# A small MLP between two attention stages: four blocks joined into one that works batch by batch

## The edit

The three functions become one, `mlp_and_turn`, in one block. The first moments open it. Per batch, the centring moves from DVE's `tensor_scalar` to ACT's `Identity` with scale and bias; the output's moments are taken by DVE right after the sum; ACT takes their square root, normalises the output tiles (again `Identity` with scale and bias) and takes the turned tiles into `XT`; TensorE turns the output of batch n-3 at the end of slot n. `o_ps` has two banks, so the second product of batch b waits for the sum of batch b-2 and no longer for that of b-1. The order within ACT's and TensorE's slots is new. In the diff, removed bodies that the listing above shows are left out.

```diff
--- before.py
+++ after.py
@@ -133,20 +133,14 @@
         if debug == "A":
             store_tokens(nc, a, Z)
             return
-        mean = sb("mean", [P, NT])
-        inv_dev = sb("inv_dev", [P, NT])
         XT = sb("XT", [P, B, S])
         VAR = sb("VAR", [P, B, S])
         layer_w = layer_weights(nc, a, ctx)
         layer_w["ident"] = mlp_w["ident"]
-        token_moments(nc, a, stats, mean, inv_dev, 1e-6, "m2_")
-        attention_mlp(nc, a, X, Z, mean, inv_dev, stats, mlp_w,
-                      layer_w["table_loads"] + layer_w["attention_loads"](0))
+        mlp_and_turn(nc, a, X, Z, stats, mlp_w, layer_w["table_loads"] + layer_w["attention_loads"](0), XT)
         if debug == "M":
             store_tokens(nc, a, X)
             return
-        token_moments(nc, a, stats, mean, inv_dev, 1e-5, "m3_")
-        turn_tokens(nc, a, X, mean, inv_dev, XT)
         for layer in range(DEPTH):
             taken = []
 
@@ -880,39 +874,9 @@
         nc.release_semaphore(s)
 
 
...
+def mlp_and_turn(nc, a, X, Z, stats, weights, next_loads, XT):
 
     MC = MLP // P
     with ExitStack() as ctx:
@@ -926,31 +890,43 @@
             return a["semaphores"].enter_context(nc.semaphore("mlp_" + name))
 
         ident, w1, w2, b1, ln2, b2_rows = (weights[x] for x in ("ident", "w1", "w2", "b1", "ln2", "b2_rows"))
+        eps_in, eps_out = sb("eps_in", [P, 1]), sb("eps_out", [P, 1])
+        moments = sb("moments", [P, NT, 2])
+        dev, inv_dev, minus_mean = sb("dev", [P, NT]), sb("inv_dev", [P, NT]), sb("minus_mean", [P, NT])
         y = sb("y", [P, 2, TPB, D])
         yT = sb("yT", [P, 2, S])
         hid = sb("hid", [P, 2, MC, S])
         base = sb("base", [P, 2, TPB, D])
+        out_stats = sb("out_stats", [P, 2, TPB, 6])
+        out_moments = sb("out_moments", [P, 2, TPB, 2])
+        out_dev = sb("out_dev", [P, 2, TPB])
+        out_inv = sb("out_inv", [P, 2, TPB])
+        out_shift = sb("out_shift", [P, 2, TPB])
+        w = sb("w", [P, 2, TPB, D])
         t_ps = ps("t_ps", [P, S])
         h_ps = ps("h_ps", [P, MC, S])
-        o_ps = ps("o_ps", [P, S])
+        o_ps = ps("o_ps", [P, 2, S])
+        turn_ps = ps("turn_ps", [P, S])
         loaded = sem("loaded")
...
+        moments_done, dev_done, inv_done, shift_done = sem("moments"), sem("dev"), sem("inv"), sem("shift")
+        y_made, turned, yT_made = sem("y_made"), sem("turned"), sem("yT_made")
+        h_filled, h_made = sem("h_filled"), sem("h_made")
+        o_filled, added = sem("o_filled"), sem("added")
+        base_half, base_made = sem("base_half"), sem("base_made")
+        out_stats_done, out_moments_done = sem("out_stats"), sem("out_moments")
+        out_dev_done, out_inv_done, out_shift_done = sem("out_dev"), sem("out_inv"), sem("out_shift")
+        w_made, out_turned, XT_made = sem("w_made"), sem("out_turned"), sem("XT_made")
         block = ctx.enter_context(nc.Block())
 
         def tiles(buf, b):
-            first = b * TPB
-            return buf[:, bass.ds(first, TPB), :]
+            return buf[:, b * TPB:(b + 1) * TPB, :]
+        def batch_or_none(b):
+            return b if 0 <= b < B else None
 
         def run(eng, slot):
-            over(slot, B + 2)
+            for n in range(-1, B + 3):
+                slot(n)
 
         @block.sync
         def _(sp):
@@ -961,167 +937,182 @@
 
         @block.vector
         def _(dve):
-            def centre(b):
+            nc.vector.memset(eps_in[:], 1e-6)
+            nc.vector.memset(eps_out[:], 1e-5)
+            for t in range(NT):
+                nc.vector.bn_aggr(moments[:, t, :], stats[:, t, :]).then_inc(moments_done, 1)
+            dve.wait_ge(dev_done, 1)
+            nc.vector.reciprocal(inv_dev[:], dev[:]).then_inc(inv_done, 1)
+            dve.wait_ge(inv_done, 1)
+            nc.vector.scalar_tensor_tensor(out=minus_mean[:], in0=moments[:, :, 0], scalar=-1.0, in1=inv_dev[:],
+                                           op0=ALU.mult, op1=ALU.mult).then_inc(shift_done, 1)
+            def slot(n):
+                b = batch_or_none(n - 2)
+                if b is None:
+                    return
+                par = b % 2
+                dve.wait_ge(o_filled, b + 1)
+                dve.wait_ge(base_made, b + 1)
+                nc.vector.tensor_tensor(tiles(X, b), o_ps[:, par].rearrange("p (t d) -> p t d", d=D),
+                                        base[:, par], ALU.add).then_inc(added, 1)
+                dve.wait_ge(added, b + 1)
+                for t in range(TPB):
+                    nc.vector.bn_stats(out_stats[:, par, t], X[:, b * TPB + t, :]).then_inc(out_stats_done, 1)
+                dve.wait_ge(out_stats_done, (b + 1) * TPB)
                 if b - 1 > 0:
-                    dve.wait_ge(turned, b - 1)
+                    dve.wait_ge(out_dev_done, b - 1)
                 for t in range(TPB):
...
+                    nc.vector.bn_aggr(out_moments[:, par, t], out_stats[:, par, t]).then_inc(out_moments_done, 1)
+                dve.wait_ge(out_dev_done, b + 1)
+                if b - 1 > 0:
+                    dve.wait_ge(w_made, b - 1)
+                nc.vector.reciprocal(out_inv[:, par], out_dev[:, par]).then_inc(out_inv_done, 1)
+                dve.wait_ge(out_inv_done, b + 1)
+                nc.vector.scalar_tensor_tensor(out=out_shift[:, par], in0=out_moments[:, par, :, 0], scalar=-1.0,
+                                               in1=out_inv[:, par], op0=ALU.mult, op1=ALU.mult
+                                               ).then_inc(out_shift_done, 1)
+            run(dve, slot)
 
         @block.gpsimd
         def _(pool):
             def slot(n):
...
+                b = batch_or_none(n - 1)
+                if b is None:
+                    return
+                if b - 1 > 0:
+                    pool.wait_ge(added, b - 1)
+                nc.gpsimd.tensor_tensor(base[:, b % 2], tiles(X, b), tiles(Z, b), ALU.add).then_inc(base_half, 1)
+                pool.wait_ge(base_half, b + 1)
+                nc.gpsimd.tensor_tensor(base[:, b % 2], base[:, b % 2],
+                                        b2_rows[:].unsqueeze(1).to_broadcast([P, TPB, D]),
+                                        ALU.add).then_inc(base_made, 1)
 
             run(pool, slot)
 
         @block.scalar
         def _(act):
+            act.wait_ge(moments_done, NT)
+            nc.scalar.activation(dev[:], moments[:, :, 1], ACT.Sqrt, bias=eps_in[:]).then_inc(dev_done, 1)
+            act.wait_ge(shift_done, 1)
+            def centre(b):
+                if b - 1 > 0:
+                    act.wait_ge(turned, b - 1)
+                for t in range(TPB):
+                    T = b * TPB + t
+                    ins = nc.scalar.activation(y[:, b % 2, t, :], Z[:, T, :], ACT.Identity,
+                                               bias=minus_mean[:, T:T + 1], scale=inv_dev[:, T:T + 1])
+                ins.then_inc(y_made, 1)
+            def take_yT(b):
+                act.wait_ge(turned, b + 1)
+                if b - 1 > 0:
+                    act.wait_ge(h_filled, MC * (b - 1))
+                nc.scalar.activation(yT[:, b % 2, :], t_ps[:], ACT.Identity, bias=ln2[:, 1:2],
+                                     scale=ln2[:, 0:1]).then_inc(yT_made, 1)
+            def hidden(b, c):
+                act.wait_ge(h_filled, MC * b + c + 1)
+                if b - 1 > 0:
+                    act.wait_ge(o_filled, b - 1)
+                nc.scalar.activation(hid[:, b % 2, c, :], h_ps[:, c, :], ACT.Relu,
+                                     bias=b1[:, c:c + 1]).then_inc(h_made, 1)
+            def deviation(b):
+                act.wait_ge(out_moments_done, (b + 1) * TPB)
+                if b - 1 > 0:
+                    act.wait_ge(out_inv_done, b - 1)
+                nc.scalar.activation(out_dev[:, b % 2], out_moments[:, b % 2, :, 1], ACT.Sqrt,
+                                     bias=eps_out[:]).then_inc(out_dev_done, 1)
+            def normalise(b):
+                act.wait_ge(out_shift_done, b + 1)
+                if b - 1 > 0:
+                    act.wait_ge(out_turned, b - 1)
+                for t in range(TPB):
+                    ins = nc.scalar.activation(w[:, b % 2, t, :], X[:, b * TPB + t, :], ACT.Identity,
+                                               bias=out_shift[:, b % 2, t:t + 1], scale=out_inv[:, b % 2, t:t + 1])
+                ins.then_inc(w_made, 1)
+            def take_turned(b):
+                act.wait_ge(out_turned, b + 1)
+                nc.scalar.activation(XT[:, b, :], turn_ps[:], ACT.Copy).then_inc(XT_made, 1)
+            centre(0)
             def slot(n):
...
+                this, done, turn = batch_or_none(n), batch_or_none(n - 2), batch_or_none(n - 3)
+                if batch_or_none(n + 1) is not None:
+                    take_yT(n + 1)
+                if this is not None:
+                    hidden(this, 0)
+                if done is not None:
+                    deviation(done)
```

(97 more changed lines are left out.)

## What the kernel has to compute

```python
x = L0_attn_inputs                                   # (8, 512, 128) f32
x = x + attn_ref(_layernorm(x))                      # first residual block
x = x + ffn_ref(_layernorm(x, eps=1e-05))            # second residual block, DEPTH = 2 layers

# end of attn_ref, "inputs" being the layer-normed x it was given:
x = attn_out + inputs
y = _layernorm(x, ln2_g, ln2_b)                      # eps 1e-06, with gain and bias
y = relu(einsum('bsd,dm->bsm', y, W1) + b1)          # 128 -> 512
y = einsum('bsm,md->bsd', y, W2) + b2                # 512 -> 128
return x + y

# ffn_ref then runs, per layer: shift_token, q k v, local attention over windows of 64,
# and a gated (gelu) feed-forward, each with its residual.
```

## Baseline

| what | value |
|---|---|
| time, median of 3 runs | 1599.19 us (1599.14 to 1600.25) |
| the profiled execution | 1601.15 us, span 1599.4 us |
| first moments of all tiles | from 622.0 us of the span |
| MLP, first turn to last sum | from 630.6 us to 726.6 us |
| second moments, then the turn to columns | from 727.8 us to 741.9 us |
| first table load of the local attention | at 742.2 us |
| one turn of four tiles on TensorE near full clock (at 638.9 and 740.6 us) | 0.60 to 0.66 us |
| taking a turned batch into `XT` on ACT | 598 ns |
| ACT table loads from 620 to 742 us | one, 1.28 us, ahead of the first of the two square roots |
| POOL's two additions for `base` of a batch (at 660.5 and 661.9 us) | 1.29 + 1.26 us |
| mean granted TensorE clock, 642 to 727 us | 0.86 of full |

### Its profile

How to read it: one execution, slowest core, us unless ns; L and a number is a source line. 1 busy time by engine, 2 the same in 40 slices (tenths; PEclk the granted TensorE clock), 3 DMA queues, 4 the chain that set the end, 5 groups by cost and what they waited for, 6 DMA issues and landing times. The chain is left out here.

```text
span 1599.4 us, 26941 instructions
## 1 busy us (share of the span) xinstructions
PE 1303.0 (81%) x9092; PEld 610.4 (38%) x9156; DVE 1178.1 (74%) x2033; ACT 1009.1 (63%) x2284; POOL 787.2 (49%) x957
## 2 busy tenths in 40 slices
PE   3489989989989785785799999877968999998596
PEld 1122222322222122453455555542325555555243
DVE  5778888888888663325788888858648888888493
ACT  3246766666666564233789998844248899888422
POOL 4566666767666201112767776710057677665000
PEclk9579999999999998887999999988979999999698
DMA  3523333333333201000111111101011111110001
GB/s 101 99 56 59 72 60 74 60 71 63 62 65 60 47 1 52 1 1 22 31 25 28 28 25 25 28 1 43 0 37 25 25 31 24 25 25 18 0 0 55
DMA packets 161404, 60.94 MB, mean 38 GB/s; under 512 B 139722, under 2 KB 153076, under 8 KB 161268
## 3 DMA queue, kind: packets, MB, share of 16 engines
q1 hardware_dynamic: 161268, 59.22, 17.6%
HBM read 8.73 MB, written 2.10 MB: 7 GB/s over the span
## 5 line engine op out<-in xcount | busy, mean ns | idle before, releaser
L639 DVE TENSOR_REDUCE row_max<-max_ps 128x2 f32<-128x1024 f32 x256 | 312.8, 1222 | 71.0 <-PE max_ps L451 69.6
L691 ACT ACTIVATE prob<-scores_ps 128x1024 f32<-128x1024 f32 x256 | 262.2, 1024 | 148.2 <-PE scores_ps L431 144.7
L1677 POOL TENSOR_TENSOR la_turned<-la_raw,lw_rot 128x1024 f32<-128x1024 f32 x64 | 150.7, 2354 | 287.0 <-ACT la_raw L1569 154.4
L1558 ACT ACTIVATE la_s<-la_s,la_bias,la_inv 128x128 f32<-128x128 f32 x512 | 223.0, 440 | 7.7 <-DVE la_bias L1471 7.4
L1314 PE MATMUL la_ring<-lw_wqkv,la_hT 128*128 128x512 f32 x384 | 203.9, 642 | 24.9 <-ACT la_hT L1553 13.4
L431 PE MATMUL scores_ps<-stack 128*128 128x512 f16 x512 | 155.8, 386 | 41.8 <-ACT prob L691 41.1
L1683 POOL TENSOR_TENSOR la_turned<-la_turned,la_swapped 128x1024 f32<-128x1024 f32 x64 | 150.5, 2352 | 5.0
L465 PE MATMUL heads_ps<-prob,v_pad 128*32 128x512 f32 x1024 | 137.4, 609 | 1.1 <-ACT prob L691 1.1
L451 PE MATMUL max_ps<-stack 24*128 24x512 f16 x512 | 102.5, 397 | 31.6 <-DVE row_max L639 19.2
L1446 DVE TENSOR_TENSOR la_swapped<-la_ring,lw_rot 128x256 f32<-128x256 f32 x256 | 91.9, 415 | 31.6 <-ACT la_raw L1569 20.5
L431 PEld LDWEIGHTS scores_ps<-stack 128*128 128x128 f16 x512 | 34.2, 97 | 208.7 <-ACT prob L691 161.7
(11 more groups left out here) (165 smaller groups left out, 2795.6 us busy)
## 6 DMA issues: line engine op xcount, KB each, us to landing
la_v_back<-la_v_own SPq DMA_DIRECT2D x112, 128.0 KB, 2.3
X<-in_x SPq DMA_DIRECT2D x8, 256.0 KB, 5.2
stack<-stack_tok SPq DMA_TRANSPOSE x128, 3.2
out<-X SPq DMA_DIRECT2D x8, 256.0 KB, 2.4
lw_wqkv<-in_wqkv SPq DMA_DIRECT2D x2, 768.0 KB, 4.7
stack<-shift_row SPq DMA_DIRECT2D x64, 2.0 KB
lw_rot<-in_rot SPq DMA_DIRECT2D x2, 512.0 KB, 6.4
lw_w<-in_fw SPq DMA_DIRECT2D x2, 341.0 KB
```

The lines of the kernel that those rows point to most:

```text
L639: nc.vector.tensor_reduce(row_max[:, grp % 2, w // 2, :, w % 2], max_ps[:], AX.X, ALU.max).then_inc(max_made, 1)
L691: nc.scalar.activation(prob[:, c % 4, 2 * pr:2 * pr + 2, :], scores_ps[:], ACT.Exp, scale=1.0 / LOGIT_SCALE).then_inc(exp_made, 1)
L1558: ins = nc.scalar.activation(s_ps[:, place(h), :], s_ps[:, place(h), :], ACT.Exp, bias=bias[:, T % 2, h:h + 1], scale=inv[:, T % 4, h:h + ...
L1677: nc.gpsimd.tensor_tensor(spun, raw[:, T % 2].rearrange("p s (h f) -> p s h f", f=LD), rot[:, T % TPB, :, 0, :].unsqueeze(2).to_broadcast( ...
```

## On the chip

New time over old: 0.977, so faster.

The kernel takes 1563.89 us, the median of four runs from 1561.78 to 1566.07, beside 1599.72 us before (1599.14 to 1600.53): ratio 0.977, 95% interval 0.9752 to 0.9788, or 35.8 us less. The two profiled executions lie 39.7 us apart (spans 1599.4 and 1559.7 us). The runs of the new kernel spread more than those of before, and their spans go with the mean granted clock: 1559.7 us at 0.941, 1564.1 us at 0.935. Why it spreads was not traced. Stages are therefore compared between profiles, where the lengths of instructions can be seen.

What follows compares the result with a forecast made beforehand. TensorE was taken to set the pace: after its first product ends at 637 us, about seven slots of 8.8 us until 699, last product 3.8, tail about 6, near 709 instead of 742; about 32 us less, 1567 us, range 1560 to 1576.

Steps and rivals of the forecast that it cites:

- its wait for sum and centring: MLP, each batch: TensorE's next turn waits until DVE has added one batch and centred another; idle 4 us of 13.2 us.
- a clock that fell with it: MLP before: granted clock 0.86, first product often over 5 us against 3.60 us at full clock; should stay full after.
- the second moments and the turn to columns: Behind the MLP: 14 us as separate stages, claimed hidden after the change except for one batch.
- the tail: After the last product: sum, statistics, root, normalising, turn and taking, about 6 us.
- nothing behind the part would change: After the changed part: the rest of the kernel keeps its time, so about 32 us less carries through.
- The slot: MLP, TensorE per batch: 3.6 first product, 3.8 second, 0.6 for each of two turns: 8.6 us, expected 8.6 to 9.5.
- ACT's work: MLP, per batch: takings 3.5 us, eight scale-and-bias operations 3.5, root and taking into XT 0.9: 7.9 us, close to TensorE's.
- A step that was idle: MLP, second bank: it lets a product start before the last sum; no separate size given.
- A step that was not priced: MLP before: POOL's additions run beside the four centring operations, which take 3.13 us; no cost given for them.
- The way to a slower time: MLP: ACT's strict order makes engines wait in turns, slot 13.5 us, kernel 1603 us; chance of slower 0.02.

## Afterwards

### Why the prediction held, and where it was off

**The main cause.** Between the two profiles the changed part, from the first moments to the start of the local attention, went from 120.2 to 80.1 us. Of these 40.1 us, 29.9 come from the order in DVE's queue alone. In the kernel before, the centring of a coming batch stood behind the sum, which waits for TensorE's last product, while TensorE's next turn waited for that centring: a loop of TensorE, sum, centring, TensorE in every slot. With the two lines of the centring put ahead of the sum in the old kernel, and nothing else changed, it took 1570.3 us against 1600.8 us for the old kernel run beside it, the part 90.3 us against 120.2, and a slot (the time for one batch) 7.44 us against 13.19. With the centring back on DVE and behind the sum, the new kernel took 1585.2 us instead of 1563.9, and the part 104.8 us instead of 80.1. The 5.75 us by which a slot got shorter are three costs in a chain:

| cost, per slot | us | shown by |
|---|---|---|
| sum and undisturbed centring that TensorE waits for | 2.03 | slot 9.47 without POOL's additions, 7.44 with the new order |
| centring slowed by POOL | 2.02 | four operations 3.13 us, 1.11 without POOL's additions |
| lower clock behind the wait | 1.70 | first product 5.29 us, 3.60 without POOL's additions |

The last row holds for three of the five slots with the wait; behind the other two waits the lower clock cost 0.8 us more. The other 10.2 us are what is left between that run (90.3 us) and the new kernel (80.1 us), and they lie where the joined block acts. Behind the last sum 9.2 us went (15.5 to 6.4), because six of the eight batches are normalised and turned before it ends; ahead of the first turn 3.0 us went (8.6 to 5.6); and the stretch of the slots, which now holds those turns, is 2.0 us longer (68.1 against 66.2 us). That this is the joining and not ACT's centring shows where the new kernel had its centring back on DVE: behind the last sum it took the same 6.4 us, and ahead of the first turn 5.9. There POOL's additions no longer waited for the block of the first moments to end, so that only the last of the four ran beside the first centring, and the first eight centring operations took 3.07 us where the old kernel's took 6.25. The joining was not run alone. This split is of single profiled executions, and that of the new kernel was the fastest of its four; by the medians the old kernel with the new order is only 6.4 us behind the new kernel (1570.3 and 1563.9 us), so the order has the larger share by either count. Moving the centring to ACT is one way to take it off the loop and was not needed for it in the old kernel: on DVE, but early, it cost TensorE nothing. Early on DVE inside the joined block was not tried.

**What was right.** That TensorE set the pace by its wait for sum and centring, 4 us a batch (measured 3.83), and by a clock that fell with it; that both would go; that the second moments and the turn to columns would be hidden but for the end (I said one batch; the turns of two stood behind the last sum, and the tail took 6.4 us for about 6 forecast); that nothing behind the part would change (857.2 and 856.5 us). The time came out at 1563.9 us against 1567 forecast, inside 1560 to 1576. It is nearer than the sum was: the part ended 5.8 us ahead of its forecast in the profile, and the other three runs of the new kernel took 1.2 to 4.3 us longer than the profiled one.

**What was off.** The slot was forecast at 8.6 to 9.5 us and put into the sum at 8.8; it is 7.88. I added the lengths of TensorE's groups: 3.6 + 3.8 + 0.6 + 0.6. Each of these is the length of a group up to the end of its last matmul, while the next group starts before that end: from start to start they take 3.44 (661.72 to 665.16), 3.57 (665.16 to 668.73), 0.44 and 0.43 us. A slot without a turn of the input or of the output took 7.44 us. The forecast put the end of the first product at 637, the start of the last product at 699 and the end of the part at 709 us; they came at 637.9, 692.4 and 703.2, so the slots between were 7.5 us too long in the forecast and the two ends together 1.7 us too short. ACT's work was mis-sized in the same way. The forecast had 7.9 us a slot as a sum of lengths; from start to start it is 7.06 us (a slot of 7.88 less ACT's one wait of 0.82), so ACT was less near to setting the pace than I thought.

**A step that was idle.** I gave the second bank of the output product a part in the gain, that a product could start before the last sum. With one bank the new kernel took 1560.8 us, its interval (0.9722 to 0.9774 of before) overlapping that with two (0.9752 to 0.9788), the slot the same 7.88 us; two turns and a first product already stand between a sum and the next product that needs the bank.

**A step that was not priced.** The prediction named POOL's additions (of `X`, `Z` and `b2` into `base`) beside the centring but not what they cost. Leaving them out of the old kernel gave 1578.9 us, 22 us less: 2.0 us a slot by the shorter centring and another 1.7 by the clock, which stayed full behind a wait of 1.8 us and had fallen behind one of 3.8; the opening gave 4 us more. The GPSIMD Engine Reference of the Trainium skill says in its section Specifications that POOL's way to SBUF is shared with DVE, and that DVE instructions in a two-port mode, or with two SBUF inputs, contend with it. The traces agree: the two-input operation that makes the output's shift in the new kernel took 0.55 to 0.82 us beside POOL and 0.16 without. The centring's `tensor_scalar` on 128x128, of which no run shows the mode, took 843 ns on average beside POOL (642 to 727 us of the old kernel) and 341 without its additions.

**The side that did not happen.** The way to a slower time was that ACT's strict order makes the engines wait in turns, for a slot of 13.5 us. In the new kernel ACT's root of the output's variance, 0.29 us, stands between two takings of the hidden layer, and TensorE has no idle time from 638.5 to 696.5 us; from 623.1 to 703.2 us ACT has one table load, the first.

### What to carry to other kernels

Look for an instruction that a fast engine needs soon, queued behind one that waits for that same engine: moving it ahead cost nothing here and gave three quarters of what the changed part gained (29.9 of 40.1 us), without a new buffer or another engine. Price such a wait with what follows it, the clock of TensorE above all, and look at what runs beside the operations in it. Take pipelined matmuls from start to start when a slot is summed up, not by their lengths.

### What the runs showed of the hardware

- DVE's `tensor_scalar` in float32 was slowed nearly threefold beside POOL's additions (four in 3.13 us, 1.11 us alone), while DVE's `bn_stats` stayed at 275 to 281 ns on average with POOL beside it or not, and POOL's additions at 1.26 to 1.30 us (one of 1.34 us).
- What the lower clock cost was not in proportion to the wait ahead of it. Behind waits of 1.81 us the first product took 3.60 us each time (mean granted clock of the stretch 0.97); behind waits of 3.83 us it took 5.29 to 5.74 us (0.84 in the old kernel); behind three waits of 3.40 us, each of which followed a turn of 0.60 us, it took 5.28, 5.30 and 3.60 us. Inside a slow first product the weight loads start 0.86 us apart, inside a fast one 0.43 us, a ratio of two, as between 1.2 and 2.4 GHz. TensorE: Matmul & The Clock Gate, a page of the Trainium skill, gives in its Part 1 these two values as the cold and the warm state of the clock; the two spacings agree with their ratio.
